# Softplus of a state-space layer: rounding by VectorE for all four chunks, rounding errors of chunks 1 to 3 by GpSimd

### What is the reference?

```python
dt_r = dbl[..., :DT_RANK]
dt = jax.nn.softplus(dt_r @ W_dt + b_dt)
A = -jnp.exp(A_log)

def step(h, inps):
    x_t, dt_t, B_t, C_t = inps
    dA = jnp.exp(dt_t[..., None] * A)
    h = dA * h + (dt_t * x_t)[..., None] * B_t[:, None, :]
    y_t = jnp.einsum('bds,bs->bd', h, C_t)
    return (h, y_t)
```

### Which lines change?

VectorE rounds all four chunks, those of 2 and 3 behind the products by x of chunks 0 and 1. GpSimd subtracts to get the errors of chunks 1, 2 and 3; VectorE keeps the error of chunk 0. ScalarE no longer makes the sum 1 + u of chunks 2 and 3 on its own, and takes the logarithm of chunk 2 ahead of the copy of the first transposed chunk.

```diff
-        def lifted(c):
-
-            nc.scalar.wait_ge(M["soft_exp_ready"], c + 1)
-            nc.scalar.activation(log_err[:, c], soft(c), ACT.Identity, bias=1.0).then_inc(M["lifted"], 1)
...
                 pool.wait_ge(M["pads_clear"], 3)
+                for c in range(1, NC):
+                    pool.wait_ge(M["round_ready"], c + 1)
+                    nc.gpsimd.tensor_tensor(log_err[:, c], soft(c), log_err[:, c], ALU.subtract
+                                            ).then_inc(M["pool_err_ready"], 1)
                 for c in range(CPB, NC):
                     pool.wait_ge(M["dt_ready"], c + 1)
                     times_x(nc.gpsimd, c)
...
-                def error_below(c):
-
-                    dve.wait_ge(M["lifted"], c - CPB + 1)
-                    nc.vector.scalar_tensor_tensor(out=log_err[:, c], in0=log_err[:, c], scalar=-1.0, in1=soft(c),
-                                                   op0=ALU.add, op1=ALU.subtract).then_inc(M["dve_err_ready"], 1)
-
                 def give_back(c):
 
                     dve.wait_ge(M["soft_ln_ready"], c + 1)
-                    dve.wait_ge(M["dve_err_ready"], c + 1)
-                    nc.vector.tensor_tensor(dt[:, :, chunk[c]], dt[:, :, chunk[c]], log_err[:, c],
-                                            ALU.add if c < CPB else ALU.subtract).then_inc(M["dve_log_ready"], 1)
+                    if c:
+                        dve.wait_ge(M["pool_err_ready"], c)
+                    else:
+                        dve.wait_ge(M["dve_err_ready"], 1)
+                    nc.vector.tensor_tensor(dt[:, :, chunk[c]], dt[:, :, chunk[c]], log_err[:, c], ALU.add
+                                            ).then_inc(M["dve_log_ready"], 1)
...
                 rounded(0)
                 error(0)
                 rounded(1)
-                error(1)
                 for c in range(CPB):
                     give_back(c)
                     delta(c)
                     dve.wait_ge(M["dt_ready"], c + 1)
                     times_x(nc.vector, c)
-                for c in range(CPB, NC):
-                    error_below(c)
+                    rounded(CPB + c)
                 for c in range(CPB, NC):
                     give_back(c)
                 for c in range(CPB, NC):
                     delta(c)
                 recurrence_vector(dve)
...
                 exponential(2)
                 magnitude(3)
                 exponential(3)
-                lifted(2)
+                logarithm(2)
                 act.wait_ge(M["B_cols_ready"], 1)
                 hold_turned(0, turned_bank[0])
-                lifted(3)
-                logarithm(2)
                 recurrence_scalar(act)
```

More of the change, by code:

```diff
@@ L245, in macaron_kernel @@
             "soft_ln_ready", "round_ready", "dve_err_ready", "dve_log_ready", "dt_ready",
-            "dtx_ready", "lifted", "bc_ready", "x_plus_b", "dtxT_psum", "dtxT_ready", "B_cols_psum", "B_cols_ready",
+            "dtx_ready", "pool_err_ready", "bc_ready", "x_plus_b", "dtxT_psum", "dtxT_ready", "B_cols_psum", "B_cols_ready",
             "scaled_ready", "dBx_psum", "dA_ready", "scan_done", "hC_ready", "summed", "yz_ready", "yzT_psum", "yzT_ready", "o_psum",
```

### Where does the old version spend its time?

The page is one execution under the profiler, slowest core; times in us unless marked ns, Lnnn a source line. Parts: engine busy times, 40 slices in busy tenths (PEclk is TensorE's granted clock), DMA queues, the critical chain, the costliest instruction groups (busy, mean ns, idle before and its releaser), DMA issues. The chain is left out here.

```text
span 445.7 us, 8862 instructions
## 1 busy us (share of the span) xinstructions
PE 395.8 (89%) x3158; PEld 361.8 (81%) x3158; DVE 320.5 (72%) x497; ACT 264.5 (59%) x488; POOL 257.6 (58%) x186
## 2 busy tenths in 40 slices
PE   8878889895798989999999899999899786997894
PEld 8877879895663477899988799998789786997894
DVE  3844445462698899999999999999578933554451
ACT  3214324341397999999999999995353133343330
POOL 5055655644001039999999999999500072666633
PEclk9899989999799999999999999999999996999998
DMA  7918681110300354443534435442270311111100
GB/s 214 327 31 252 198 322 37 43 31 32 94 0 8 95 91 71 159 139 128 165 122 146 150 119 171 127 141 85 97 283 0 99 43 26 36 45 37 43 31 25
DMA packets 42732, 47.50 MB, mean 107 GB/s; under 512 B 13313, under 2 KB 34370, under 8 KB 42178
## 3 DMA queue, kind: packets, MB, share of 16 engines
q1 hardware_dynamic: 39746, 40.80, 29.5%
q0 software_dynamic: 2944, 6.13, 5.3%
HBM read 37.38 MB, written 9.54 MB: 105 GB/s over the span
## 5 line engine op out<-in xcount | busy, mean ns | idle before, releaser
L861 POOL TENSOR_TENSOR w_sb<-phase,w_sb 128x1024 f32<-128x1024 f32 x62 | 144.7, 2399 | 0.0
L942 DVE TENSOR_TENSOR_SCAN phase<-phase,psum 128x1024 f32<-128x1024 f32 x64 | 142.1, 2271 | 3.0 <-PE psum L1083 2.2
L651 PE MATMUL psum<-phase 128*128 128x128 f32 x736 | 92.4, 280 | 0.1
L651 PEld LDWEIGHTS psum<-phase 128*128 128x128 f32 x736 | 88.5, 197 | 0.3 <-issue 0.2
L376 POOL DMA_INDIRECT phase<-token_rows,token_row x46 | 46.6, 1012 | 69.8 <-DVE token_row L481 56.4
L999 ACT ACTIVATE phase<-dtxT,B_cols 128x256 f32<-128x256 f32 x192 | 80.4, 514 | 0.2
L1101 PE MATMUL psum<-ident,w_sb 128*128 128x128 f32 x512 | 67.8, 276 | 4.6 <-POOL w_sb L861 1.2
L1009 ACT ACTIVATE phase<-dt,neg_A 128x1024 f32<-128x1024 f32 x64 | 70.2, 1155 | 0.0
L563 ACT ACTIVATE phase<-psum 128x512 f32<-128x512 f32 x46 | 27.4, 595 | 67.8 <-PE psum L651 43.1
L1101 PEld LDWEIGHTS psum<-ident,w_sb 128*128 128x128 f32 x512 | 56.4, 141 | 10.4 <-POOL w_sb L861 8.7
L502 DVE TENSOR_TENSOR phase<-phase,psum 128x512 f32<-128x512 f32 x46 | 31.5, 685 | 46.3 <-PE psum L651 23.8
(11 more groups left out here) (171 smaller groups left out, 405.0 us busy)
## 6 DMA issues: line engine op xcount, KB each, us to landing
w_sb<-c_rows SPq DMA_DIRECT2D x32, 512.0 KB, 3.8
w_sb<-ffn_w SPq DMA_DIRECT2D x16, 512.0 KB, 7.8
B_diag<-dt SPq DMA_DIRECT2D x4, 1024.0 KB
phase<-B_diag SPq DMA_DIRECT2D x32, 128.0 KB, 3.7
token_rows<-x_tok SPq DMA_DIRECT2D x8, 264.0 KB, 5.0
w_sb<-ffn_w SPq DMA_DIRECT2D x8, 256.0 KB, 7.7
x_tok<-attn_x SPq DMA_DIRECT2D x4, 256.0 KB, 4.2
x_tok<-x_rows SPq DMA_DIRECT2D x4, 256.0 KB, 3.9
```

The costliest lines, as they stand in the source:

```text
L651: last = nc.tensor.matmul(psum[:, 2 * k + part, c * P:(c + 1) * P], w1_tile[:, t % W1_RING, part * F + c * P:part * F + (c + 1) * P], xsT_ ...
L861: nc.gpsimd.tensor_tensor(hC[:, k % HC_RING, :], H[:, k % H_RING, :], C_sb[:, j % C_RING, :], ALU.mult).then_inc(M["hC_ready"], 1)
L942: nc.vector.tensor_tensor_scan(H[:, k % H_RING, :], dA[:, k % DECAY_RING, :], dBx_bank[k % SLOTS], 0.0, ALU.mult, ALU.add).then_inc(M["sca ...
```

### What were the times without the change?

| what | us |
|---|---|
| median of 3 runs (lowest to highest) | 445.12 (443.22 to 448.58) |
| the profiled execution: its own time | 447.45 |
| the profiled execution: its span | 445.7 |
| VectorE busy in the span | 320.5 (72%) |
| ScalarE busy | 264.5 (59%) |
| GpSimd busy | 257.6 (58%) |
| TensorE matmul busy | 395.8 (89%) |

### Faster or slower?

Slower: a run takes 1.3% more time than it did.

| | us |
|---|---|
| changed kernel, median of 10 runs (lowest to highest) | 453.44 (449.32 to 458.27) |
| kernel before, median of 10 runs, three of them those known from the start | 449.06 (443.22 to 453.35) |
| ratio, 95% interval | 1.0127 (1.0072 to 1.0182) |
| span of the profiled execution, before and after | 445.7 and 449.5 |

The change makes the kernel slower by 1.3%. The ratio leaves out runs over 1.5% above the fastest one of the same kernel (four of before's ten, two of the change's ten), while the medians are of all runs and differ by 4.4 us.

What follows compares the result with a forecast made beforehand. GpSimd's products by C bound the recurrence, starting after VectorE's dt of chunk 2; VectorE's 2.2 us less work, only partly available, and a 1.4 us wait left that moment unchanged, sum 0 within about 0.3 us: 445.1 us, range 443.0 to 447.5.

Steps and rivals of the forecast that it cites:

- The pace behind the softplus: Recurrence: GpSimd's 62 products by C, 2.4 us each without idle time, set the pace, entered when VectorE finishes dt of chunk 2.
- 2.2 us of work: VectorE in the softplus: loses errors of 1.23 and 2.35 us, gains two roundings of 0.69 us; only part can be had.
- the wait for GpSimd's last error: VectorE before the last give-back: error of chunk 3 comes near 161.1 us, VectorE is ready at 159.7, waits 1.4 us.
- The step that failed: Softplus, GpSimd's subtractions: 2.35 us for one tile, with the last give-back and dt of chunk 2 at 1.2 us each.
- Mutual blocking: GpSimd's subtractions beside VectorE's additions: a whole-tile hold-up makes dt of chunk 2 1 to 2 us later, time 446.5 us.
- The rival, hand-over and new order: Experiments' rival for the softplus path: handing errors between engines and the new order cost the time, about 3.3 us; no chance given.

### Why was the prediction wrong?

The forecast was 445.1 us, between 443.0 and 447.5, with no change against before; the changed kernel took 453.44 us. Of the 8.3 us between them, 3.9 us are a rise of before's own median, from 445.12 us over three runs to 449.06 over ten, and 4.4 us are the difference between the two kernels.

What it had right was the place. The pace behind the softplus is GpSimd's, which begins when VectorE has finished `dt` of chunk 2: in every trace the products by C then ran with 0.0 to 1.0 us of idle time in all, so what delayed that moment delayed the end of these products.

The forecast said that VectorE loses 2.2 us of work, that only part of it can be had, and that the wait for GpSimd's last error eats the rest, so that the sum is 0. Without blocking that holds: with GpSimd filling the error tiles in place of subtracting, every wait kept, the path from the first rounding to GpSimd's products by x was 17.47 us against 17.26 before. The forecast wait of 1.4 us measured 1.64 us there.

The step that failed is the size of one term: that a subtraction takes GpSimd 2.35 us and leaves VectorE's instructions beside it at 1.2 us. Mutual blocking was named only as the way to the other side, with 1 to 2 us and a chance of 0.05 for slower by over 1%. It measured 3.3 us on the path, 20.55 us against 17.26: the give-back of chunk 0 (the addition that returns the rounding error) grew from 1.22 to 2.86 us, VectorE's product by x for chunk 1 from 1.22 to 2.04, and the last subtraction from 2.36 to 3.28. The forecast let one instruction meet one; with three subtractions strung along a VectorE that is seldom idle, the first met one VectorE instruction with two SBUF inputs, the second met two, and the third one. The Trainium skill, page "SBUF — State Buffer", section "Who interferes with whom", states that a VectorE instruction with two SBUF inputs contends with a GpSimd instruction that reads SBUF and not with one that only writes it, that contention on the port pair the two engines share is an exclusive lock, and that issue order decides who blocks. By that rule each meeting is a wait for the rest of the other's instruction, and the traces agree on each point: 2.86 us for the give-back that came second, 3.31 us for the subtraction that came second, 1.22 us beside fills.

The main cause of the slowdown is that blocking. Three GpSimd subtractions of idle memory, added to the kernel before with nothing that waits for them, made the path 5.1 us longer and the kernel 1.45% slower; fills of nearly the same length (2.2 to 2.3 us against 2.4) from the same moments made the path longer by nothing. With the changed kernel's subtractions put back on VectorE no instruction was stretched, and the path was 18.46 us, 2.1 us under the change although VectorE had more work. The rival, hand-over and new order, is worth 0.2 us on the path, as the fills in the changed kernel show.

A second, smaller part was not in the forecast at all. TensorE ran the filler work ahead of the recurrence at half clock: its 24 filler multiplications (of the identity, with a result that nobody uses) took 4.24 us (5.13 us in a second trace) where before they took 2.94, and the first scan then waited 0.76 us (1.34 us) for TensorE. GpSimd's products by C had 0.4 and 0.9 us of idle time before them, where before they had none, and the stage up to the end of these products is 3.7 and 4.4 us longer in the two traces. That late products by x bring the half clock about is a reading of the order of events and not shown.

The stage's 3.7 and 4.4 us lie inside the interval of the ratio, 3.2 to 8.2 us. The middle of that interval, 5.7 us, is more than the stage shows, while medians of all runs gave 4.4 us in the first comparison and 3.2 when both kernels were timed again together on one chip. A straight line through all runs with a recorded clock, of time against the mean granted clock, puts the change 2.4 us (within 0.8) over before, or near 4.6 us, an estimate, when the slow stretch that belongs to the change is counted back in. Whether anything beyond the stage belongs to the change stays open. Scatter outside the stage is as large as the effect: behind the products by C the traces of all kernels, whose code there is the same, take from 128.5 to 132.7 us more. The kernel with idle fills came out 0.8% slower with an unchanged stage, and on the same line it lies 0.5 us under before (within 1.0), so its loss went with a lower clock.

The range, up to 447.5 us, was drawn around three runs of before from 443.2 to 448.6 us. Before's own median over ten runs, 449.06 us, lies above it, so the range was too narrow for the scatter as well.

### What carries over to other kernels?

Before moving an elementwise operation from VectorE to an idle GpSimd, count the VectorE instructions beside it that take two inputs from SBUF: here each meeting cost 0.8 to 1.6 us, and three moved subtractions of about 1.2 us each cost 3.3 us. What ran unhindered beside GpSimd's reads in these traces is a VectorE instruction with one of its two inputs in PSUM (1.22 us, as alone), or, in place of those reads, a GpSimd instruction that only writes. Look for the cost in the duration of one instruction against its siblings of the same shape, since a blocked instruction shows no idle time.

### What did the runs show of the hardware that was not expected?

- The blocked instruction's record is stretched: the same give-back of 128x1024 values took 1.22 us alone and 2.86, 2.87, 3.37 and 3.39 us blocked, over two traces of the change and the one with idle subtractions, with the engine shown as busy. VectorE's busy sum of the change, 320.4 us, hardly differs from before's 320.5, though it had less work.
- When the blocked one is VectorE, nearly all of its work comes after the block: in the changed kernel GpSimd's first subtraction ended at 152.64 us and the give-back at 153.72, 1.08 us later, against 1.22 us for one alone.
- TensorE's granted clock fell where it waited for VectorE. The stretches of 3 us from 156 to 168 us of the changed kernel (PE busy, PEld busy, DVE, ACT, POOL, PEclk, DMA share, GB/s):

```profile
156.00:159.00 3.00, 1.29 (x10) 0.86 (x9) 2.97 (x4) 2.74 (x4) 2.08 (x1) 1.00 0.54 197
159.00:162.00 3.00, 1.93 (x11) 1.64 (x12) 2.97 (x4) 0.45 (x1) 1.23 (x2) 0.69 0.00 0
162.00:165.00 3.00, 3.00 (x18) 2.60 (x17) 1.05 (x1) 1.63 (x4) 3.00 (x1) 0.50 0.17 43
165.00:168.00 3.00, 3.00 (x21) 3.00 (x20) 2.62 (x3) 3.00 (x8) 0.46 (x2) 0.67 1.10 176
```

The third of these stretches before, in the change's second trace, and with fills for the subtractions (second trace); then the filler multiplications before and in the changed kernel:

```profile
162.00:165.00 3.00, 2.54 (x17) 1.73 (x17) 2.94 (x4) 3.00 (x6) 1.36 (x1) 1.00 0.87 70
...
162.00:165.00 3.00, 3.00 (x18) 2.94 (x16) 1.06 (x1) 3.00 (x8) 1.83 (x1) 0.50 0.71 183
...
162.00:165.00 3.00, 3.00 (x30) 2.93 (x30) 1.36 (x2) 2.86 (x7) 2.11 (x3) 1.00 0.54 142
```

```profile
159.50 2.94 PE L342 MATMUL psum<-ident 128*128 128x128 f32 x24
...
164.25 4.24 PE L342 MATMUL psum<-ident 128*128 128x128 f32 x24
```

Before, the clock stood at 1.00 in all of them. In the changed kernel TensorE had been busy for 1.29 us of 3 and then for 1.93, while the clock went to 0.69 and then to 0.50, the lower of its two levels (1.2 GHz). The three stretches below 1.00 take 0.31, 0.50 and 0.33 of 3 us each away, which is 3.4 us of 449.5, or 0.008 of the run's mean clock. The kernel with the subtractions back on VectorE shows 0.51 and 0.50 from 162 to 168 us, after a wait of 1.91 us for VectorE; the one with fills waited 1.90 us at the same place and kept 1.00 in both of its traces. So a path that is 1.2 us late went with the slow clock and one that is 0.2 us late did not; what decides between them isn't shown.
